# Second half of the first image on ScalarE's queue, both statistics in a row, eight warm-ups, and a new order of many steps

**Profile.** One profiled execution on the slowest core, in us unless ns is written; L12 is line 12 of the kernel. 1 busy time (PEld: TensorE's weight loads), 2 busy tenths in 40 slices (PEclk: granted clock), 3 DMA queues, 4 the chain that ended last, 5 costly groups with the idle time before them and its releaser, 6 DMA issues.

```text
span 344.5 us, 6292 instructions; the slowest of 8 cores (339.4 to 344.5 us)
## 1 busy us (share of the span) xinstructions
PE 330.0 (96%) x2310; PEld 300.5 (87%) x2310; DVE 233.4 (68%) x615; ACT 169.9 (49%) x311; POOL 57.9 (17%) x56
## 2 busy tenths in 40 slices
PE   5999999899999999999999999999999999979986
PEld 5788998788999999888989999789999999869775
DVE  5756589996997986956654785737252627888625
ACT  2476743265774615236865314276855646324320
POOL 2003000450024310022060010050300100250050
PEclk9999999999999999999999999999999999989999
DMA  3830104556644154091144534291100000740192
GB/s 99 192 95 0 65 7 121 128 136 156 149 98 98 43 131 104 20 197 32 25 123 98 125 95 93 65 162 23 61 3 2 0 2 4 149 97 1 33 244 95
DMA packets 27631, 29.03 MB, mean 84 GB/s; under 512 B 7184, under 2 KB 20944, under 8 KB 27600
## 3 DMA queue, kind: packets, MB, share of 16 engines
q1 hardware_dynamic: 22912, 24.10, 29.0%
q10 hardware_dynamic: 4688, 4.53, 6.4%
HBM read 13.80 MB, written 2.23 MB: 47 GB/s over the span
## 4 chain that ended last, share of the span: by engine, by line
PE 76%; DVE 15%; issue 4%; DMA 2%; ACT 1%; POOL 0%; SPq 0%; DVEq 0%; POOLq 0%
PE total L1046 16%; PE total L984 11%; PE total L1102 7%; PE slot L880 4%; PE slot L886 4%; PE slot L889 4%; PE slot L887 4%; PE slot L882 4%; PE slot L881 4%; PE slot L1034 3%; PE slot L1026 3%; PE slot L1027 3%; PE slot L1030 3%; DVE normed L1667 2%; PE slot L995 2%
## 5 line engine op out<-in xcount | busy, mean ns | idle before, releaser
L984 PEld LDWEIGHTS total<-e0T,imageT 128*128 128x128 f32 x512 | 59.1, 192 | 4.2 <-DMA e0T<-blocks 2.1
L984 PE MATMUL total<-e0T,imageT 128*128 128x128 f32 x512 | 60.8, 276 | 1.9 <-DMA e0T<-blocks 1.9
L1046 PE MATMUL total<-x,e 128*128 128x128 f32 x512 | 60.9, 275 | 0.0
L1046 PEld LDWEIGHTS total<-x,e 128*128 128x128 f32 x512 | 59.7, 192 | 0.8
L609 ACT ACTIVATE e<-slot,negmax 128x1024 f32<-128x1024 f32 x32 | 35.7, 1115 | 29.5 <-DVE negmax L1438 27.1
L1438 DVE TENSOR_REDUCE negmax<-slot 128x1 f32<-128x1024 f32 x32 | 38.7, 1218 | 13.9 <-PE slot L889 13.0
L666 ACT ACTIVATE silu<-slot 128x512 f32<-128x512 f32 x32 | 19.0, 597 | 35.0 <-PE slot L882 32.6
L1102 PE MATMUL total<-routed_down,e0T 128*128 128x128 f32 x256 | 33.1, 282 | 1.0 <-POOL e0T L483 1.0
L1102 PEld LDWEIGHTS total<-routed_down,e0T 128*128 128x128 f32 x256 | 32.0, 198 | 1.9 <-POOL e0T L483 1.2
L483 POOL TENSOR_TENSOR e0T<-e0T 128x512 f32<-128x512 f32 x16 | 20.3, 1290 | 78.2 <-DMA e0T<-combine_scratch 78.2
L1446 DVE STREAM_TRANSPOSE blocks<-e 128x1024 f32<-128x1024 f32 x24 | 29.4, 1233 | 4.7 <-DMA e0T<-blocks 4.3
(11 more groups left out here) (211 smaller groups left out, 604.6 us busy)
## 6 DMA issues: line engine op xcount, KB each, us to landing
e0T<-blocks SPq DMA_DIRECT2D x160, 64.0 KB, 2.0
e0T<-combine_scratch SPq DMA_DIRECT2D x24, 256.0 KB, 7.6
image<-in_x SPq DMA_DIRECT2D x8, 256.0 KB, 4.3
imageT<-in_x_tokens SPq DMA_DIRECT2D x4, 512.0 KB, 5.3
e0T<-blocks ACTq DMA_DIRECT2D x32, 64.0 KB, 2.2
out<-tokens SPq DMA_DIRECT2D x8, 256.0 KB, 2.2
e0T<-combine_scratch ACTq DMA_DIRECT2D x8, 256.0 KB, 8.0
e<-in_L_ffn_W_gate SPq DMA_DIRECT2D x1, 256.0 KB, 6.3
```

What stands on the lines that cost most here:

```text
L984: last = eng.matmul(total[k][:, tile(j)].rearrange("p (a j) -> p a j", a=QUADS), imageT[n % 2][:, m, :], exps[:, m], start=(m == 0), stop= ...
L1046: last = eng.matmul(total[k][:, tile(j)], e1[:, t, tile(i)], x1[n % 2][:, t, :], start=(t == 0 and j == 0), stop=(t == T - 1 and j == TK - ...
```

**Old kernel.**

| What | Value |
|---|---|
| Time, median of 3 runs | 347.65 us (346.95 to 347.74) |
| The profiled execution's own time | 346.17 us |
| Span of its slowest core | 344.5 us (cores 339.4 to 344.5) |
| TensorE matmuls busy | 330.0 us (96%) |
| TensorE weight loads busy | 300.5 us (87%) |
| VectorE busy | 233.4 us (68%) |
| ScalarE busy | 169.9 us (49%) |
| GpSimd busy | 57.9 us (17%) |
| Chain that ended last | TensorE 76%, VectorE 15%, issue 4%, DMA 2% |

**Reference program.**

```python
x = x + proj(attention(group_norm(x)))        # 128 channels, 1024 places, one head, 32 groups
t = to_tokens(x)                              # 1024 tokens of 128 channels
n = layer_norm(t)
c = n / norm(n)
t = t + softmax((c @ c.T) ** 2) @ n
m = layer_norm(t)
shared = (silu(m @ shared_gate) * (m @ shared_up)) @ shared_down
p = softmax(m @ router)                       # 8 experts, the best 2 kept with their probabilities
routed = sum over e of combine[e] * ((silu(m @ W_gate[e]) * (m @ W_up[e])) @ W_down[e])
out = from_tokens(t + shared + routed)
```

**Change tried.** The second half of the first image is loaded by ScalarE's queue, ahead of the folded weights, and no longer by SyncE. VectorE takes both halves' statistics and sums before the low parts of the image, which now stand behind the sums and behind the group variance. Eleven first warm-ups become eight, and the fold of the values goes behind the shift. The rest moves steps against their neighbours on every engine, with `USES` following; no step is added or left out.

```diff
@@ SyncE
-                for k in range(K):
+                for k in range(K if n > 0 else 1):
                     eng.dma_start(image[:, cols(k)], x[n][:, cols(k)]).then_inc(image_loaded[k], 16)
             load_experts()
+            load_image(2)
             load_tokens(1)
-            load_image(2)
...
@@ ScalarE
+            load(image[:, cols(K - 1)], x[0][:, cols(K - 1)], image_loaded[K - 1])
             load(qkv_sb, qkv_w.rearrange("(a o) c -> o a c", a=3), queries_loaded)
...
             first_fold_hi()
-            folded_queries_hi()
             first_query_hi(0)
...
             exp0(0, 3)
+            folded_queries_hi()
...
@@ TensorE
-            warm_up(11)
+            warm_up(8)
             group_means(0)
             fold_queries()
             warm_up(3)
-            fold_values()
             first_fold()
             warm_up(1)
+            first_shift()
+            fold_values()
             warm_up(1)
-            first_shift()
             first_queries(0)
...
             attend(0, 2)
             queries(1)
-            turn_weights(6)
             attend(0, 3)
             project_shift(1)
+            turn_weights(6)
             turn_weights(7)
...
@@ VectorE
             pad_shared()
             channel_half(0, 0)
-            first_image_lo(0)
             channel_half(0, 1)
             channel_sums(0)
+            first_image_lo(0)
+            group_variance(0)
             first_image_lo(1)
-            group_variance(0)
             group_scale(0)
...
             read_shift(1)
-            channel_half(2, 0)
             row_max(1, 0)
             row_max(1, 1)
             transpose_blocks(1, 0)
             row_max(1, 2)
             transpose_blocks(1, 1)
+            divide(0, 1)
             transpose_blocks(1, 2)
             row_max(1, 3)
-            divide(0, 1)
+            channel_half(2, 0)
             split_weight(0)
             add_attended(0, 0)
             ln1_stats_half(0, 0)
             channel_half(2, 1)
             transpose_blocks(1, 3)
...
```

More of the change, by code:

```diff
@@ L37 @@
     ("shift", 0), (("turned", 3), 0), ("groups", 1), (("scores", 4), 0), (("scores", 5), 0), (("scores", 6), 0),
-    (("turned", 4), 0), (("scores", 7), 0), (("turned", 5), 0), ("query", 1), (("turned", 6), 0), ("shift", 1),
+    (("turned", 4), 0), (("scores", 7), 0), (("turned", 5), 0), ("query", 1), ("shift", 1), (("turned", 6), 0),
     (("turned", 7), 0), (("scores", 0), 1), (("scores", 1), 1), (("scores", 2), 1), (("scores", 3), 1),
@@ L46 @@
     (("expert", 0, 1), 0), (("expert", 0, 2), 0), (("expert", 0, 3), 0), (("expert", 1, 0), 0),
-    (("expert", 1, 1), 0), (("gram", 0), 1), (("expert", 1, 2), 0), (("expert", 1, 3), 0), (("scores", 0), 3),
+    (("expert", 1, 1), 0), (("expert", 1, 2), 0), (("expert", 1, 3), 0), (("gram", 0), 1), (("scores", 0), 3),
     (("scores", 1), 3), (("scores", 2), 3), (("scores", 3), 3), (("gram", 1), 1), (("gram", 2), 1),
@@ L52 @@
     (("expert", 0, 2), 1), (("expert", 0, 3), 1), (("expert", 1, 0), 1), (("gram", 0), 2), (("gram", 1), 2),
-    (("expert", 1, 1), 1), (("expert", 1, 2), 1), (("expert", 1, 3), 1), (("gram", 2), 2), (("gram", 3), 2),
+    (("expert", 1, 1), 1), (("expert", 1, 2), 1), (("gram", 2), 2), (("expert", 1, 3), 1), (("gram", 3), 2),
     (("gram", 4), 2), (("gram", 5), 2), (("gram", 6), 2), (("gram", 7), 2), ("cosine", 3), (("gram", 0), 3),
     (("gram", 1), 3), (("gram", 2), 3), (("gram", 3), 3), (("gram", 4), 3), (("gram", 5), 3), ("normed2", 2),
-    ("router", 2), (("gram", 6), 3), (("gram", 7), 3), ("shared", 2), (("expert", 0, 0), 2), ("combine", 2),
+    (("gram", 6), 3), ("router", 2), (("gram", 7), 3), ("shared", 2), (("expert", 0, 0), 2), ("combine", 2),
     (("expert", 0, 1), 2), (("expert", 0, 2), 2), (("expert", 0, 3), 2), (("expert", 1, 0), 2),
@@ L393, in _ @@
             move_blocks(1, 2, 2)
+            move_blocks(1, 2, 0)
             move_blocks(1, 2, 3)
-            move_blocks(1, 2, 0)
+            move_blocks(1, 3, 2)
+            move_blocks(1, 3, 3)
             load_image(3)
             move_blocks(1, 3, 0)
-            move_blocks(1, 3, 2)
-            move_blocks(1, 3, 3)
+            move_blocks(2, 0, 0)
+            move_blocks(2, 0, 3)
             load_tokens(2)
-            for i in range(0, 4):
-                move_blocks(2, 0, i)
+            move_blocks(2, 0, 1)
+            move_blocks(2, 0, 2)
+            move_blocks(2, 1, 1)
+            move_blocks(2, 2, 1)
             move_blocks(2, 1, 0)
             move_blocks(2, 1, 2)
-            move_blocks(2, 1, 1)
             move_blocks(2, 1, 3)
             move_blocks(2, 3, 3)
-            move_blocks(2, 2, 1)
             move_blocks(2, 2, 2)
+            move_blocks(2, 3, 1)
             load_tokens(3)
+            move_blocks(2, 3, 0)
             move_blocks(2, 3, 2)
-            move_blocks(2, 3, 0)
-            move_blocks(2, 3, 1)
             spread_store(0)
@@ L419, in _ @@
             move_blocks(3, 0, 3)
+            move_blocks(3, 0, 2)
             store_result(0, 0)
             move_blocks(3, 0, 1)
+            move_blocks(3, 1, 1)
             move_blocks(3, 0, 0)
             move_blocks(3, 1, 2)
-            move_blocks(3, 0, 2)
-            move_blocks(3, 1, 1)
             move_blocks(3, 1, 3)
-            move_blocks(3, 1, 0)
-            move_blocks(3, 2, 3)
             move_blocks(3, 2, 1)
             store_result(0, 1)
+            move_blocks(3, 1, 0)
             move_blocks(3, 2, 2)
-            move_blocks(3, 3, 1)
+            move_blocks(3, 2, 3)
             move_blocks(3, 3, 0)
             move_blocks(3, 3, 3)
+            move_blocks(3, 3, 1)
             spread_store(1)
@@ L536, in _ @@
             ln2_powers(0)
+            bias_tokens(3)
             for i in range(0, 4):
@@ L539, in _ @@
             ln1_powers(2)
-            bias_tokens(3)
             ln2_powers(1)
@@ L747, in _ @@
             h_high(1, 0, 1)
+            read_turned(5)
             scale_values(1)
-            read_turned(5)
             exp0(0, 7)
@@ L752, in _ @@
             read_turned(6)
+            read_turned(7)
+            for i in range(0, 3):
+                exp0(1, i)
             read_attended(0, 0)
-            read_turned(7)
-            for i in range(0, 4):
-                exp0(1, i)
+            exp0(1, 3)
             move_blocks(1, 0, 2)
@@ L761, in _ @@
             exp0(1, 5)
+            move_blocks(1, 2, 1)
             h_high(2, 0, 1)
+            cosine_hi(0, 0)
             scale_values(2)
-            move_blocks(1, 2, 1)
-            cosine_hi(0, 0)
             cosine_hi(0, 1)
@@ L771, in _ @@
             move_blocks(1, 3, 1)
+            exp0(2, 0)
             read_attended(1, 0)
-            for i in range(0, 3):
-                exp0(2, i)
+            exp0(2, 1)
+            exp0(2, 2)
             exp1(0, 1)
@@ L784, in _ @@
             exp1(0, 5)
-            exp1(0, 6)
             exp0(2, 6)
             h_high(3, 0, 1)
+            exp1(0, 6)
             exp0(2, 7)
             exp1(0, 7)
+            scale_values(3)
             move_blocks(2, 2, 3)
-            scale_values(3)
             query_hi(3)
@@ L794, in _ @@
             cosine_hi(1, 0)
+            read_attended(2, 0)
             cosine_hi(1, 1)
-            read_attended(2, 0)
             logit_exps(0)
@@ L820, in _ @@
             cosine_hi(2, 1)
+            read_attended(3, 0)
             normed2_hi(1)
-            read_attended(3, 0)
             move_blocks(3, 3, 2)
@@ L831, in _ @@
             gate_silu(1, 0, 2)
+            gate_silu(1, 0, 3)
             spread_load(1, 1, 0)
             spread_load(1, 1, 1)
-            gate_silu(1, 0, 3)
             gate_silu(1, 1, 0)
@@ L1195, in _ @@
             context_tile(0, 4)
+            gram(0, 7)
             context_tile(0, 5)
-            gram(0, 7)
+            context_tile(0, 6)
             project_shift(3)
-            context_tile(0, 6)
             context_tile(0, 7)
@@ L1217, in _ @@
                 expert(0, 0, i)
-            expert(0, 1, 0)
-            expert(0, 1, 1)
+            for i in range(0, 4):
+                expert(0, 1, i)
+            down(0, 0, 0)
             gram(1, 0)
-            expert(0, 1, 2)
-            expert(0, 1, 3)
-            down(0, 0, 0)
             scores(3, 0)
+            down(0, 0, 1)
             scores(3, 1)
-            down(0, 0, 1)
             scores(3, 2)
@@ L1233, in _ @@
             gram(1, 2)
+            down(0, 1, 1)
             gram(1, 3)
-            for i in range(1, 4):
-                down(0, 1, i)
+            down(0, 1, 2)
+            down(0, 1, 3)
             gram(1, 4)
+            gram(1, 5)
             context_tile(1, 0)
-            gram(1, 5)
             scores(3, 4)
@@ L1246, in _ @@
             scores(3, 6)
-            context_tile(1, 3)
-            context_tile(1, 4)
+            for i in range(3, 6):
+                context_tile(1, i)
             scores(3, 7)
```

(101 more changed lines are left out.)

1 line of the change is left out of this document (removed).

**Estimate beforehand.** TensorE was taken to bound nearly all of the kernel. From 347.65 us, 0.5 us for the start gave 347.15, and a little for the reorders 347.0 us, with 345.7 to 348.3 for 8 in 10.

**Effect.** The edit saved 0.52% of the run time.

| | Before | After |
|---|---|---|
| Time, median of 9 runs each | 347.23 us | 345.34 us |
| Ratio after / before | | 0.9948 (95% interval 0.9924 to 0.9972) |
| The profiled execution's own time | 346.17 us | 345.1 us |
| Span of its slowest core | 344.5 us | 343.3 us |
| Mean of its eight cores' spans | 342.43 us | 341.55 us |

The change is faster by 0.52%, 1.8 us, with an interval of 1.0 to 2.6 us. I had forecast 347.0 us from 347.65, with 345.7 as the low end. One run of the changed kernel, at 366.43 us with two cores at a granted clock of 0.918, is left out of the ratio.

The account below looks back on a forecast made before the run.

Parts of the forecast that it names:

- TensorE is full, and what comes earlier stays earlier: After the first 16 us TensorE is busy 59.99 and 60.00 of 60 us, so an earlier start should carry to the end.
- The start gains 0.5 us: First image's load and statistics: second statistics start near 6.0 us instead of 6.59; gain 0.6 - 0.1 = about 0.5 us.
- The low parts cost 0.1 us in VectorE's waits: At the start, low parts move into VectorE's waits for TensorE and GpSimd and may cost 0.1 us there.
- The first half is put back by 0.1 us by sharing the DMA engines: First image's load: both halves now share the DMA engines, which may put the first back by 0.1 us.
- Eight warm-ups end before the earlier sums: TensorE's start: eight warm-ups instead of eleven are over before the earlier sums arrive; no size of its own.
- The weights land late and take the start's gain back: Contrary case: folded weights, now last, take back 0.5 us; with VectorE holding up TensorE and another slip, 348.8 us; slower 0.18.
- The third image's statistics in VectorE's full stretch cost nothing: Statistics of 0.68 us move into VectorE's 50 to 57 us; TensorE's following 1.08 us wait at 60.70 should not grow.
- The remaining reorders are without a sign, about zero: Moves between neighbours behind the start: about +/-0.8 us without a sign, since TensorE has little idle time left there.

Follow-up runs that it names:

- the late reorders alone: Kernel before with only TensorE's reorders from the second image's first down projection, VectorE's from its experts and ScalarE's one there; 346.52 us, ratio 0.9999 (0.9976 to 1.0022).

**Why the prediction was right about the size of the start's gain and wrong about the rest.**

The forecast was 347.0 us, 0.65 us faster than 347.65; measured were 345.34 us and a ratio of 0.9948 (0.9924 to 0.9972), so 1.8 us faster, and the time lay below the forecast range of 345.7 to 348.3. The starting point had moved as well: the kernel before, at 347.65 us over 3 runs, stood at 347.23 over 9, which is 0.4 of the 1.7 us between forecast and result; the rest is gain that the forecast did not have.

**The main cause.** The gain has two parts of about the same size. The steps of the start alone, put into the old kernel (second half loaded on the other queue, statistics in a row, eight warm-ups, the values folded later), lowered the mean span of the eight cores by 0.63 us (standard error 0.15), and the remaining reorders alone by 0.72 us (0.18). Both together lowered it by 1.33 us (0.24), from 342.51 to 341.18, where the two figures come from different sessions. By the time of the slowest core neither part alone is clear of zero (ratios 0.9981, 0.9958 to 1.0004, and 0.9987, 0.9967 to 1.0006). One kernel speaks against a plain sum: the whole change with five warm-ups holds all the reorders, its queries began no sooner than with the old start, and its mean span was 342.43 us, that of the kernel before.

**TensorE is full, and what comes earlier stays earlier: right for the start, not for every start.** Over the traces of three kernels with the old start and two with the new one, VectorE's first maximum of the second image came 0.53 us sooner at 44 us (standard error 0.22), and TensorE's turn of the second image's combine weights 0.82 us sooner at 218 us (0.34). With only the load of the second half moved, the first queries came 0.38 us sooner than in the three kernels with the old start, but nothing was left of it at 218 us, and the mean span did not fall.

**The start gains 0.5 us: right in size, by two misses that cancel.** In the same traces the first matmul of the queries moved from 11.89 (24 cores, standard error 0.14) to 11.35 us (16 cores, 0.17), 0.54 us. I had the statistics gain 0.6 us and lose 0.1. In truth the second statistics began 1.2 us sooner (6.43 to 5.21 us) and the sums reached TensorE 1.2 us sooner (8.15 to 6.97 us), and 0.65 us of that was lost again before the queries. That the difference came out as forecast is luck.

**The low parts cost 0.1 us in VectorE's waits: too low.** The largest piece of the 0.65 us is here: from the sums at TensorE to the scale of the group norm it took 1.71 us with the old start and 2.17 with the new one. In the new order the low part of the second half runs beside GpSimd's step for the group norm, which the scale waits for. VectorE and GpSimd rows of the kernel before (fourth core), then of the changed one (sixth core):

```profile
7.86 0.68 DVE L1364 TENSOR_TENSOR h_lo<-image,h_hi 128x512 fp32r<-128x512 f32 x1
9.14 0.57 POOL L507 TENSOR_TENSOR gn_rstd<-gn_var,exponents 128x1 f32<-128x1 f32 x1 [5.92 <-DVE gn_var L1633]
9.74 0.16 DVE L1641 TENSOR_TENSOR gn_scale<-gn_rstd,gnw 128x1 f32<-128x1 f32 x1 [0.69 <-POOL gn_rstd L507]
```

```profile
7.83 0.68 DVE L1366 TENSOR_TENSOR h_lo<-image,h_hi 128x512 fp32r<-128x512 f32 x1
7.99 0.94 POOL L509 TENSOR_TENSOR gn_rstd<-gn_var,exponents 128x1 f32<-128x1 f32 x1 [4.78 <-DVE gn_var L1635]
8.97 0.16 DVE L1643 TENSOR_TENSOR gn_scale<-gn_rstd,gnw 128x1 f32<-128x1 f32 x1 [0.46 <-POOL gn_rstd L509]
```

GpSimd's step took 0.57 us on all 32 core traces with the old order on VectorE and 0.94 or 0.95 us on all 32 with the new one. The two kernels that have the moved load and differ in this order alone show it too, and there the queries came 0.33 us later with the new order. A kernel with that low part behind the scale was not run. The remaining 0.2 us of the loss lie behind the scale, where the clock has a part: the first pair of fold matmuls took over 0.6 us on 10 of 16 cores with eight warm-ups, and on 5 of 24 with eleven.

**The first half is put back by 0.1 us by sharing the DMA engines: wrong sign.** The first statistics began at 4.60 us on average, 0.28 us sooner than the 4.88 before; over all traces it is 4.58 us with the load moved (40 cores) and 4.91 without (24 cores). The folded weights used to share the transfers with the image; now they come behind it. The Trainium skill says in "DMA: Bandwidth & Descriptors", section "Queues, rings and completion order", that each DMA engine takes turns packet by packet among the queue rows that have work, which goes with this, though no run here shows the turns themselves.

**Eight warm-ups end before the earlier sums: wrong on half the cores.** On the slowest core the sums stood at 5.90 us and TensorE took them at 6.84, behind the warm-ups. In that trace four cores took them so, 0.5 to 0.9 us late, and the other four within 0.05 us. In the kernel before it was four and four too, so the warm-ups are on the path of some cores at either count. With the new load and the new order but eleven of them, one core's sums stood at 6.01 us and were taken at 7.86, and the mean span was 342.76 us, no gain at all. Nor are they free to remove. With five, the sums were taken at 6.51 us on average, but the granted clock rose after 10 us on all eight cores and the queries came at 11.89 us. With eight, 4 of 16 cores rose after 11 us, as against 1 of 39 in the five kernels with eleven; in the whole change the two late cores began the queries at 12.4 us on average and the six others at 11.0 us. So the gain of the start lives between two limits, the sums waiting for TensorE and TensorE waiting for its clock. The Trainium skill describes this in "TensorE: Matmul & The Clock Gate", section "Part 1: The HAM clock gate (the "warmup" mystery)", as a clock that is halved at first and rises at a point that varies from run to run; the traces agree, 0.77 us for the pair of fold matmuls at the lower clock and 0.47 us at the upper.

**The weights land late and take the start's gain back: did not happen.** On the slowest core TensorE went from the sums at 6.84 us straight to the weights' matmul at 7.13 us with no wait, and it waited there on no other core of the two traces with the new start.

**The third image's statistics in VectorE's full stretch cost nothing: right.** VectorE took 18.29 us from the second image's first maximum to its sixth in both orders (13.51 + 4.78 and 13.68 + 4.61 us), and the wait of TensorE for the moved blocks near 60 us, which follows, did not grow: 0.89 us on average over the five kernels with the statistics in the idle place, 0.81 over the three with them in the full stretch.

**The remaining reorders are without a sign, about zero: this step made the forecast fail.** The forecast gave them 0.15 us; alone they took 0.72 us off the mean span (standard error 0.18). The reason I gave, that TensorE has little idle time left there, was read from the two fullest stretches of 60 us. The stretches beside them were not full, as two more windows of the kernel before show (busy time of TensorE first):

```profile
60.00:120.00 60.00, 58.19 (x416) 53.33 (x417) 52.87 (x134) 34.48 (x67) 17.13 (x10) 1.00 0.50 115
300.00:345.00 45.00, 37.45 (x242) 33.65 (x241) 27.34 (x53) 11.39 (x17) 10.10 (x8) 0.96 0.38 97
```

Laid over 64 core traces, three parts of the gain show. The stretch from the second image's sixth maximum to the third image's third, near 62 to 85 us, where TensorE waits for the moved blocks, fell from 22.62 (40 cores with the old early order, standard error 0.11) to 22.25 us (24 cores, 0.06), 0.37 us, or 0.30 us without the trace of the late reorders alone, in which one core's clock was at its lower level from 79.6 to 83.0 us. The stretch from 246 to 291 us fell by 0.09 us in every core. The end, from the last combine to the last addition, fell by about 0.16 us in the median over the cores (21.36 to 21.20) in the three other kernels with the new order there; in the trace of the whole change half the cores reach 21.2 us and half lie at 21.5 to 21.7, and the median is 21.35. With the old order the medians are 21.36 in three kernels, but that of the kernel with the load alone is 21.63, so this part is the least firm. The late reorders alone gave the last two again and 0.23 us of mean span. Which of the early moves makes the 0.37 us was not tried, so its cause stays open.

**How much of the 1.8 us is chance.** The three parts of the rest sum to 0.37 + 0.09 + 0.16 = 0.62 us, the start to 0.54, together 1.16 us; the mean spans say 1.33 us with a standard error of 0.24. Beside the other experiments the kernel before ran at a median of 346.43 and 346.31 us, where it had 347.23 beside the change. Two standard errors round 1.33 us are 0.9 to 1.8 us, so the runs fit a true gain somewhat below the 1.8 us measured; the half microsecond between the two isn't explained by anything found.

**What to carry to other kernels.**

When the time is that of the slowest of many cores, compare the same step on all cores of several traces: fixed gains of 0.1 us show there, and one core's trace can be off by more than the whole change. Judge a start with warm-ups by the first useful matmul and later points and not by the sums ahead of it, and try load, order and number of warm-ups together: here the load alone, the load with the new order, and five warm-ups instead of eight gave nothing. Before a step moves into an engine's wait, look at what the other engine does in that wait: a low part of the image that VectorE computed there made GpSimd's step 0.37 us longer, and the start hung on that step. A list of many small reorders isn't zero because none of its waits is large; look at all stretches, and at the least full ones first.

**What the runs showed of the hardware that I had not expected.**

**The last normalisation takes VectorE between 2.2 and 5.6 us, by how much GpSimd multiplies beside it.** Its eight steps of 128x128 took 2.20 us on one core of the kernel before and 5.61 us on its slowest core. What differs is what GpSimd does at the time. The undisturbed core (core 1), and then the slowest one (core 3), VectorE and GpSimd rows of the timeline:

```profile
298.40 2.54 POOL L483 TENSOR_TENSOR e0T<-e0T 128x512 f32<-128x512 f32 x2
...
300.62 2.20 DVE L1667 TENSOR_SCALAR normed<-tokens,ln_negmean,ln_rstd 128x128 f32<-128x128 f32 x8
302.75 0.67 DVE L1517 TENSOR_TENSOR e0T<-silu,slot 128x512 f32<-128x512 f32 x1
302.87 2.95 POOL L483 TENSOR_TENSOR e0T<-e0T 128x512 f32<-128x512 f32 x2 [1.93 <-DMA e0T<-combine_scratch]
```

```profile
300.57 2.52 POOL L483 TENSOR_TENSOR e0T<-e0T 128x512 f32<-128x512 f32 x2 [1.73 <-DMA e0T<-combine_scratch]
301.01 5.61 DVE L1667 TENSOR_SCALAR normed<-tokens,ln_negmean,ln_rstd 128x128 f32<-128x128 f32 x8
303.65 2.63 POOL L483 TENSOR_TENSOR e0T<-e0T 128x512 f32<-128x512 f32 x2 [0.56 <-DMA e0T<-combine_scratch]
```

In the first, GpSimd is idle while VectorE normalises; in the second the combine rows land later and GpSimd multiplies beside it, and only VectorE gives way: GpSimd's pair of multiplies took 2.52 us beside it and 2.54 us alone. Over all 64 core traces the normalisation took 2.20 to 2.40 us on the 16 cores where GpSimd worked for at most 0.52 us of it, 4.0 to 4.3 us on the 26 with 2.4 to 2.9 us, and 5.4 to 5.6 us on the 4 with 4.4 to 4.8 us (correlation 0.996, though a longer step also meets more of GpSimd's work). On the slowest core TensorE then ran dry for 2.36 us, and behind that gap, from 307.1 us on, the granted clock of that core fell to its lower level for a while, which the clock records show and which leaves its mean at 0.995. From the third image's combine to the fourth's, cores took 25.3 to 28.9 us in the traces of all kernels, and the longer the normalisation, the longer this stretch (correlation 0.85). The Trainium skill, in "SBUF — State Buffer", section "🔬 SBUF: two separate sides", says that VectorE in some modes and GpSimd lock one pair of SBUF ports against each other for a whole instruction; the two traces agree in that VectorE hardly gets on while GpSimd multiplies, but no run took GpSimd's multiplies away, so the cause is argued and not shown. It goes the other way round too: with VectorE's low part already running, it is GpSimd's step of the group norm that stretches, from 0.57 to 0.94 us, and this the runs with the old and the new place of the low part do show.

**A DMA issue of the block moves takes SyncE 0.59 us.** That is the median of the 1280 such issues in each trace. The 16.27 us for 23 issues before and 14.84 us for 20 after, 0.7 us each, hold waits as well, such as one issue of 1.99 us on the slowest core before.
